# Cross-attention reads its input transposed, TensorE sends only the row means across, and the feed-forward keeps its sums as runs of 112

**Profiler page.** One profiled execution on the slowest core, in us unless ns is written; L12 is line 12 of the kernel. 1 busy time (PEld: TensorE's weight loads), 2 busy tenths in 40 slices (PEclk: granted clock), 3 DMA queues, 4 the chain that ended last, 5 costly groups with the idle time before them and its releaser, 6 DMA issues.

```text
span 2681.2 us, 40543 instructions
## 1 busy us (share of the span) xinstructions
PE 2611.7 (97%) x13464; PEld 2314.0 (86%) x13464; DVE 1794.2 (67%) x3464; ACT 1046.1 (39%) x2037; POOL 663.9 (25%) x479
## 2 busy tenths in 40 slices
PE   6999998999999899999999999999999999999999
PEld 3888887999999788888888888887888888888887
DVE  4878864777777576666656665677665666566656
ACT  3566653666666432323222232223333223222321
POOL 0011112000010142333232323224323232323231
PEclk8999998999999899999999999999999999999999
DMA  7788878000100222111111112154111111211122
GB/s 246 249 261 252 257 236 284 24 24 24 38 32 1 85 72 72 49 63 55 53 66 60 59 48 71 48 181 154 57 60 60 63 55 48 71 49 63 55 71 79
DMA packets 90790, 254.48 MB, mean 95 GB/s; under 512 B 9334, under 2 KB 33878, under 8 KB 90686
## 3 DMA queue, kind: packets, MB, share of 16 engines
q1 hardware_dynamic: 85054, 227.44, 26.0%
q0 software_dynamic: 5632, 25.69, 2.7%
HBM read 218.98 MB, written 34.12 MB: 94 GB/s over the span
## 4 chain that ended last, share of the span: by engine, by line
PE 64%; DMA 1%; DVE 1%; issue 0%; ACT 0%; POOL 0%; SPq 0%; DVEq 0%; ACTq 0%
PE ps_d L1250 23%; PE ps_w L1228 10%; PE ps_x L1228 10%; PE ps_y L1228 10%; PE ps_z L1228 10%; DMA wd_raw<-in_w_down 1%; DMA out<-out_acc 0%; PE ps_w L1236 0%; PE ps_y L1236 0%; PE ps_z L1206 0%; DVE wd L1407 0%; PE ps_y L1206 0%; DVE w L1403 0%; PE ps_x L1206 0%; DVE ffn_tmp L1415 0%
## 5 line engine op out<-in xcount | busy, mean ns | idle before, releaser
L1250 PE MATMUL ps_d<-wd,hid 128*128 128x512 f32 x2688 | 616.4, 390 | 2.6 <-issue 2.6
L1250 PEld LDWEIGHTS ps_d<-wd,hid 128*128 128x128 f32 x2688 | 504.5, 188 | 107.6 <-issue 3.0
L1168 POOL TENSOR_TENSOR w_raw<-w_raw,ln 128x1024 f32<-128x1024 f32 x128 | 241.6, 1909 | 851.9 <-DMA w_raw<-in_w_up 512.3
L1446 DVE TENSOR_TENSOR out_acc<-ps_d,out_acc 128x512 f32<-128x512 f32 x448 | 308.6, 689 | 164.7 <-PE ps_d L1250 160.7
L1309 ACT ACTIVATE wd<-wd_raw 128x1024 fp32r<-128x1024 f32 x64 | 67.9, 1061 | 584.9 <-PE ps_d L1250 467.9
L1403 DVE TENSOR_TENSOR w<-w_raw,w 128x512 fp32r<-128x512 f32 x257 | 197.7, 770 | 24.9 <-ACT w L1304 24.9
L1304 ACT ACTIVATE w<-w_raw 128x512 fp32r<-128x512 f32 x257 | 157.0, 623 | 101.9 <-POOL w_raw L1168 86.0
L1322 ACT ACTIVATE gate<-gate 128x448 f32<-128x448 f32 x128 | 74.0, 578 | 274.7 <-DVE gate L1415 274.7
L686 POOL TENSOR_TENSOR w_raw<-w_raw,s_tmp 128x512 f32<-128x512 f32 x65 | 86.3, 1328 | 312.8 <-DVE w L1403 312.1
L427 PE MATMUL ps_s<-z_first 128*112 128x376 f32 x768 | 143.4, 342 | 9.4 <-DVE z_first L252 4.2
L427 PEld LDWEIGHTS ps_s<-z_first 128*112 128x112 f32 x768 | 132.6, 179 | 12.9 <-DVE z_first L252 6.8
(11 more groups left out here) (236 smaller groups left out, 5054.6 us busy)
## 6 DMA issues: line engine op xcount, KB each, us to landing
w_raw<-in_w_in SPq DMA_DIRECT2D x66, 512.0 KB, 4.2
w_raw<-in_w_up SPq DMA_DIRECT2D x64, 512.0 KB, 4.2
wd_raw<-in_w_down SPq DMA_DIRECT2D x64, 512.0 KB, 5.1
ctT_raw<-in_ctxT SPq DMA_DIRECT2D x64, 375.0 KB, 7.2
ctx_raw<-in_ctx SPq DMA_DIRECT2D x40, 512.0 KB, 7.9
zT_dram<-z_last POOLq DMA_DIRECT2D x16, 896.0 KB, 5.4
z_first<-zT_dram SPq DMA_DIRECT2D x16, 896.0 KB, 11.5
xa<-in_x SPq DMA_DIRECT2D x16, 448.0 KB, 8.2
```

The costliest lines, as they stand in the source:

```text
L1168: nc.gpsimd.tensor_tensor(raw[:, i], raw[:, i], keep["ln2"][:].unsqueeze(2).to_broadcast([P, DC, P]), ALU.mult).then_inc(weights.scaled, 1)
L1250: last = nc.tensor.matmul(ps_d[(2 * k + at) % 4][:], hid[:, g, u, j * P:(j + 1) * P], wd[:, g, v, h * 512:(h + 1) * 512], start=(g == 0 an ...
L1446: nc.vector.tensor_tensor(part, ps_d[(2 * k + at) % 4][:], part, ALU.add).then_inc(added, 1)
```

**Timings so far.**

| what | value |
|---|---|
| time, median of 3 runs | 2686.37 us (2684.72 to 2691.14) |
| profiled execution, its own time | 2682.99 us |
| its span | 2681.2 us |
| PE (TensorE matmul) busy | 2611.7 us, 97% |
| PEld (TensorE weight load) busy | 2314.0 us, 86% |
| DVE (VectorE) busy | 1794.2 us, 67% |
| ACT (ScalarE) busy | 1046.1 us, 39% |
| POOL (GpSimd) busy | 663.9 us, 25% |
| mean granted TensorE clock, share of full | 0.988 |
| DMA, whole kernel | 254.48 MB, mean 95 GB/s |

**Computes.**

```python
def _layernorm(x, eps=1e-05):
    m = jnp.mean(x, axis=-1, keepdims=True)
    v = jnp.var(x, axis=-1, keepdims=True)
    return (x - m) / jnp.sqrt(v + eps)

def cross(h, ctx, mask):
    scores = jnp.einsum('bsd,bmd->bsm', h, ctx) / 32.0
    scores = jnp.where(mask[:, None, :], scores, -1e30)
    return jnp.einsum('bsm,bmd->bsd', softmax(scores), ctx)   # zero for a batch without valid rows

x = x + cross(_layernorm(x), ctx_2048, mask)
y = _layernorm(x)
h = rmsnorm(y, ln2_w)
gate = silu(h @ W_in.T + 0.1 * tanh(attention(rmsnorm(y, ln1_w)) @ A) * (h @ A) @ B)
return x + y + (gate * (h @ W_up.T)) @ W_down.T
```

**Change tried.** The host lays out a second copy of the input, transposed, and the kernel loads it tile by tile into `xT` (two buffers of 448 KB). The eight transposes of the normalised rows are gone. TensorE transposes the row means alone, broadcast over 128 columns, which puts each row's mean along the free axis on all partitions; VectorE subtracts that from the transposed tile, and ScalarE and VectorE split the result. The reciprocal root of the variance goes into the scale of the operation that reads the scores. The mean transpose stands between the readout and the small product. The loop of cross-attention's loads over the batches is unrolled. In the feed-forward, `tz` is laid out so that the 448 moving columns of one chunk lie as four runs of 112.

```diff
                 sp.dma_start(keep["xa"][:, j, :], dram["x"][j * TS:(j + 1) * TS, :]).then_inc(keep["xa_in"][j], 16)
+                sp.dma_start(keep["xT"][:, j], dram["xT"][j]).then_inc(keep["xT_in"][j], 16)
             first.load(sp, chunks=range(first.RING))
             sp.wait_ge(b_out, 96)
...
@@ -290,6 +290,7 @@
         ve = sb("ve", [TS, 3])
         std = sb("std", [TS, 3])
         rstd = sb("rstd", [TS, 3])
+        x_scale = sb("x_scale", [TS, 2])
         res_scale, res_bias = sb("res_scale", [TS, 1]), sb("res_bias", [TS, 1])
         ps_s = pb("ps_s", [P, 2, 512])
...
             def load_xa(t):
-                wait_alone(sp, xn_ready, t.count() - 2, passed["sp"])
+                wait(sp, xst_ready, t.count(2) - 4)
                 sp.dma_start(xa[:, t.par, :], dram["x"][bass.ds(t.index * TS, TS), :]).then_inc(xa_in[t.par], 16)
+                wait(sp, xnT_lo, t.count() - 2)
+                sp.dma_start(xT[:, t.par], dram["xT"][bass.ds(t.index, 1)].rearrange("o p c n -> p (o c) n")).then_inc(xT_in[t.par], 16)
 
             def load_xb(t):
...
             first.load(sp, chunks=range(first.RING, DC))
             batch(0, False)
-            with sp.Fori(1, B - 1) as b:
-                batch(b, False)
-            batch(B - 1, True)
+            for b in range(1, B):
+                batch(b, b == B - 1)
             wait(sp, wvx_lo, 2)
             weights.load(sp, 0, ("wk", "wq"), 0, None)
...
@@ -431,14 +433,6 @@
                             prob_transposed()
                 elif tm1 is not None:
                     prob_transposed()
-                if t1 is not None:
-                    wait(pe, xn_ready, t1.count())
-                    wait(pe, v_lo, t1.count() - 4)
-                    wait(pe, ha_ready, t1.count() - 4)
-                    for c in range(DC):
-                        last = nc.tensor.transpose(ps_t[1][:, c // 4, (c % 4) * TS:(c % 4 + 1) * TS],
-                                                   xn[:, c * P:(c + 1) * P], keep["ident"][0:TS, 0:TS])
-                    last.then_inc(xT_done, 1)
                 if tm2 is not None:
                     wait(pe, z_ready, tm2.count())
                     wait(pe, pT_lo, tm2.count() + 1 if tm1 is not None else NT)
@@ -457,10 +451,16 @@
                                 last = nc.tensor.matmul(ps_r[0:TS, h, :], pT[rows_of(m), u, m, :], cx[rows_of(m), m, v, h * 512:(h + 1) * 512],
                                                         start=(m == 0 and i == 0), stop=(m == MC - 1 and i == 2))
                         last.then_inc(cx_used, 1)
+                if t2 is not None:
+                    wait(pe, xmv_ready, t2.count())
+                    wait(pe, xc_ready, t2.count() - 1)
+                    nc.tensor.transpose(ps_t[1][:, 1, 0:TS], x_mv[:, 0:1].to_broadcast([TS, P]),
+                                        keep["ident"][0:TS, 0:TS]).then_inc(mean_done, 1)
                 if tm2 is not None:
                     wait(pe, wvx_lo, 2)
                     wait(pe, zT_lo, tm2.count())
-                    wait(pe, xnT_lo, tm2.count() + 3 if t1 is not None else NT)
+                    wait(pe, v_lo, tm2.count() - 1)
+                    wait(pe, ha_ready, tm2.count() - 1)
                     for c in range(DC):
                         for i, (u, v) in enumerate(PASSES):
                             last = nc.tensor.matmul(ps_t[1][0:TS, 0, 0:VW], zT[:, u, c, :], keep["wvx"][:, v, c, :],
@@ -493,9 +493,9 @@
                     nc.scalar.activation(pT[:, 0].rearrange("p (a b) t -> p a (b t)", a=2),
                                          ps_t[0][:, :, 0:3 * TS], ACT.Copy).then_inc(pT_hi, 1)
                 if t1 is not None:
-                    wait(act, xT_done, t1.count())
+                    wait(act, xc_ready, t1.count())
                     wait(act, ctT_used, (t1.count() - 1) * DC)
-                    nc.scalar.activation(W4(xnT, 0), T4(ps_t[1]), ACT.Copy).then_inc(xnT_hi, 1)
+                    nc.scalar.activation(xnT[:, 0], xT[:, t1.par], ACT.Copy).then_inc(xnT_hi, 1)
                 if start:
                     first.split_high(act, 0, range(3, DC))
...
@@ -559,9 +559,12 @@
                     nc.vector.tensor_scalar(res_scale[:], rstd[:, 0:1], 1.0, None, ALU.add).then_inc(rsb_ready, 1)
                     nc.vector.tensor_scalar(res_bias[:], mv[:, 0:1], rstd[:, 0:1], -1.0, ALU.mult, ALU.mult).then_inc(rsb_ready, 1)
                 if t1 is not None:
-                    wait(dve, xT_done, t1.count() - 1)
-                    nc.vector.tensor_scalar(xn[:], xa[:, t1.par, :], x_mv[:, 0:1], rstd[:, 2:3],
-                                            ALU.subtract, ALU.mult).then_inc(xn_ready, 1)
+                    wait(dve, low_ready, t1.count() - 2)
+                    nc.vector.tensor_scalar(x_scale[:, t1.par:t1.par + 1], rstd[:, 2:3], -CROSS_SCALE, None, ALU.mult).then_inc(xsc_ready, 1)
+                    wait(dve, mean_done, t1.count())
+                    wait(dve, xT_in[t1.par], (t1.batch + 1) * 16)
+                    nc.vector.tensor_tensor(xT[:, t1.par], xT[:, t1.par], ps_t[1][:, 1, 0:TS].unsqueeze(1).to_broadcast([P, DC, TS]),
+                                            ALU.subtract).then_inc(xc_ready, 1)
                 odd = t is not None and t.par == 1
                 start = t is None and t1 is not None
                 if start:
@@ -574,7 +577,7 @@
                                             pT[:, 0].rearrange("p (a b) t -> p a (b t)", a=2).bitcast(F32), ALU.subtract).then_inc(pT_lo, 1)
                 if t1 is not None:
                     wait(dve, xnT_hi, t1.count())
-                    nc.vector.tensor_tensor(W4(xnT, 1), T4(ps_t[1]), W4(xnT, 0).bitcast(F32), ALU.subtract).then_inc(xnT_lo, 1)
+                    nc.vector.tensor_tensor(xnT[:, 1], xT[:, t1.par], xnT[:, 0].bitcast(F32), ALU.subtract).then_inc(xnT_lo, 1)
                 if start:
                     first.split_low(dve, 0, range(3, DC))
                 if odd:
@@ -583,10 +586,11 @@
                     wait(dve, ctT_used, t.count() * DC)
                     wait(dve, bias_ready, t.batch + 1)
                     wait(dve, bias_pad, 1)
+                    wait(dve, xsc_ready, t.count())
                     wait_alone(dve, pT_done, t.count() - 2, passed["dve"])
                     nc.vector.tensor_tensor_reduce(out=prob[:, t.par, 0:MP].rearrange("p (a m) -> p a m", a=2),
                                                    in0=ps_s[0:TS, :, 0:MH], in1=bias[:].rearrange("p (a m) -> p a m", a=2),
-                                                   scale=-CROSS_SCALE, scalar=FAR, op0=ALU.add, op1=ALU.min,
+                                                   scale=x_scale[:, t.par:t.par + 1], scalar=FAR, op0=ALU.add, op1=ALU.min,
                                                    accum_out=low[:, t.par:t.par + 1]).then_inc(low_ready, 1)
                 if tm2 is not None:
...
                     wait(dve, xst_ready, t2.count(2))
-                    wait_alone(dve, xn_ready, t2.count() - 1, passed["dve"])
+                    wait(dve, mean_done, t2.count() - 1)
                     nc.vector.bn_aggr(x_mv[:], x_stats[:]).then_inc(xmv_ready, 1)
                     wait(dve, xmv_ready, t2.count())
...
         half_w = sb("w_half", [P, 2, KH, P], F32R)
-        tz = sb("tz", [P, 3, 2, KH, BW], F32R)
+        tz = sb("tz", [P, BT, 3, 2, KH, TS], F32R)
         s_tmp = weights.s_tmp
...
 
         def moving(j, u, c):
             if j in (2, 4, 5):
-                return tz[:, (None, None, 1, None, 0, 2)[j], u, c, :]
+                return tz[:, :, (None, None, 1, None, 0, 2)[j], u, c, :]
             t, k = ((0, 0), (0, 1), None, (1, 0), None, None, (1, 1))[j]
...
         def t_place(i, u, c):
-            return quadrant(1, u, c) if i == T3 else four(tz[:, i, u, c, :])
+            return quadrant(1, u, c) if i == T3 else tz[:, :, i, u, c, :]
...
             keep["xa"] = isb("xa", [TS, 2, D])
+            keep["xT"] = isb("xT_raw", [P, 2, DC, TS])
+            keep["xT_in"] = [inner.enter_context(nc.semaphore(f"xT_in{i}")) for i in range(2)]
             keep["xa_in"] = [inner.enter_context(nc.semaphore(f"xa_in{i}")) for i in range(2)]
             first = Context(nc, dram, isb, lambda n: inner.enter_context(nc.semaphore(n)),
...
         "x": a["x"].reshape(T, D),
+        "xT": a["x"].reshape(NT, TS, DC, P).transpose(0, 3, 2, 1),
         "ctx": np.pad(a["ctx_2048"], ((0, 0), (0, MP - M), (0, 0))),
```

More of the change, by code:

```diff
@@ L264, in cross @@
         LATE = 5
-        xa, xa_in = keep["xa"], keep["xa_in"]
+        xa, xa_in, xT, xT_in = keep["xa"], keep["xa_in"], keep["xT"], keep["xT_in"]
         ctT, ctT_lo, ctT_used = first.parts, first.lo, first.used
@@ L270, in cross @@
         xb = sb("xb", [TS, 2, D])
-        xn = sb("xn", [TS, D])
         flat = lambda z: z[:].rearrange("p t o c n -> p (t o c n)")
@@ L302, in cross @@
         cx_hi, cx_lo, cx_used = (sem(n) for n in ("cx_hi", "cx_lo", "cx_used"))
```

(4 more changed lines are left out.)

**After the run.** New time over old: 1.0018, so close to no change.

The kernel became slower: 2691.71 us median (2687.45 to 2695.86, 20 runs) against 2686.44 us (2683.97 to 2691.14, 20 runs). The ratio is 1.0018, 95% interval 1.0012 to 1.0024. The profiled execution of after has a span of 2692.0 us, 10.8 more than that of before; the medians lie 5.3 apart, so the two profiles alone overstate the difference.

What follows compares the result with a forecast made beforehand. The prediction took TensorE to be the limit, so only time taken from it counts. From 2686.4 us it subtracted 6 for cross-attention and 5 for the feed-forward: 2675 us, range 2664 to 2688.

Steps and rivals of the forecast that it cites:

- cross-attention 6 us faster: Cross-attention: about 9 us saved by dropping the input transposes, less 3.5 us at the start, nets 6 us.
- the step that turned the sign: the start: Start of cross-attention: two added input blocks queue ahead of the first context chunks, 0.92 MB at 263 GB/s, costing 3.5 us.
- the largest term of the sum: Cross-attention tiles: replacing eight input transposes by one of the means saves 0.66 us a tile, 10.6 over 16, about 9 expected.
- the slack in the tile where that half was ready 0.13 us early: Cross-attention tile: VectorE ends the probabilities' low half at 338.18, TensorE would ask for it at 338.31.
- the rival that I had named as the way to the slower side: Cross-attention: VectorE's longer chain delays z transposes, DMA delays context chunks; without tz gain 2695 us; chance of slower 0.07.
- late context chunks by the added traffic: Cross-attention: the added DMA traffic delays the context chunks, about 1 us a batch.
- VectorE moves up by over 1 us a tile: Cross-attention tiles: the input's split no longer waits for TensorE, so VectorE's later work comes over 1 us earlier a tile.
- the added DMA traffic fits in steady tiles: Steady cross-attention tiles: 0.46 MB more per tile fits, the DMA share going from 0.82 to about 0.88.
- the feed-forward: Feed-forward matmuls reading tz: runs of 112 could save 8 to 10 us over four banks; half counted, 5 us.

**Why the prediction was wrong.**

I forecast 2675 us and faster; the kernel took 2691.7, 5.3 us slower than before (2686.4). I had cross-attention 6 us faster; to the first key product of the self-attention it took 10.9 us longer (443.4 against 432.5), nearly all of it at its start. The main cause of the slower time is the order of TensorE's program there. The transposes of the row means of tiles 1 and 2 stand ahead of the scores of tiles 0 and 1, and VectorE produces those means only behind all the context splits or behind the eviction of the scores. TensorE runs its program in order, so it stood idle for 15.5 us ahead of one transpose of 0.45 us, with 10.8 us of scores behind it that began 10.2 us later than before. The first readout began at 85.3 us where it had begun at 75.4, 9.9 us late. With only those two transposes moved behind or into the scores it began at 76.1, and the kernel took 2684.8 us instead of 2691.7, level with the kernel before (ratio 0.9992, 0.9983 to 1.0001). These 6.9 us alone would not outweigh the 8 us that the feed-forward gained; that nothing of the gain is left has two more reasons, the saving in the steady tiles, which did not come, and a longer self-attention.

Point by point:

- **Wrong, the step that turned the sign: the start.** It lost 9.9 us. I charged it 3.5 us for two more blocks ahead of the context's loads, and asked only about bytes. The loads cost little: with the means moved, the first readout came 0.7 us later than before. What I never did was walk the pipeline's fill, where there is no earlier work to hide a wait and where VectorE's order for tile 1 differs from the steady one.
- **Wrong, the largest term of the sum: about 9 us of the 10.6 for eight transposes in each of 16 tiles.** The steady tiles gave none of it (342.1 us against 341.1). The time between groups of z transposes fell from 21.66 to 21.24 us in one tile of a batch and rose from 22.35 to 23.02 in the other. In that other tile the eight transposes had been filler: while they ran, VectorE finished the low half of the probabilities, at 361.15 us where TensorE without them would have asked at 360.65. So 0.5 of their 0.76 us could not be saved there, and the trace of before showed it. I had read the slack in the tile where that half was ready 0.13 us early, and took it for both. The tile in which the context is split ends with VectorE behind: half of the rival that I had named as the way to the slower side. Its other half, late context chunks by the added traffic, was not borne out. With the means moved and the subtraction put behind that low half too, the waits fell from 7.2 to 0.2 us and the kernel took 2681.0 us, 3.9 less than with the means moved alone; other waits, for the context's splits, grew (2.5 to 7.1 us).
- **Half right: VectorE moves up by over 1 us a tile.** The split of the input did follow the probabilities' split sooner, but in the context tile the chain ahead of it (context chunks, reciprocal, z, then the 1.08 us subtraction in place of 0.81) did not.
- **Right: the added DMA traffic fits in steady tiles.** The share rose from 0.82 to 0.87 where I had 0.88, and with the means moved and an eighth of the added bytes the kernel was no faster (2686.3 against 2684.8 us).
- **Right mechanism, size halved too much: the feed-forward.** I saw 8 to 10 us in the slower matmuls that read the sums, and counted half since I could not tell shape from place. The layout alone gives 8 us by the ratio (0.9970, 0.9958 to 0.9981; the medians are 2677.5 and 2687.3 us). The buffer kept its size, and its reads fell from 369 to 366 ns, next to 365 for the reads of the input in the same shape.
- **Not foreseen: the self-attention**, whose code did not change, took 466.8 us in after and 461.6 in before; all four profiles with the new cross-attention and GpSimd's full scaling have 466.0 to 466.8 us, both with the old one 461.6. VectorE's scaling of the probabilities collided with GpSimd's scaling of the weights in a worse phase; with seven eighths of that GpSimd work left out, both kernels took 461.3 us there. How far this separates the medians stays open, since that cut made the kernel before faster by as much (4.3 us) as the changed one (4.5). The Trainium skill, page "SBUF — State Buffer", section "Who interferes with whom", says that a VectorE scaling like this one (`tensor_scalar`) can use the port pair that it shares with GpSimd, that the pair is an exclusive lock, and that whichever comes later blocks fully. This trace agrees in the times: two scalings that take 0.52 us by themselves took 3.65, begun 0.2 us after GpSimd's two and ended with them. Which ports they used no run shows.

The sum in the two profiles: +9.9 at the start, +1.0 in the steady tiles (within what identical code spreads), +5.2 in the self-attention, -5.3 in the feed-forward, together the 10.8 us between the spans. The medians are only 5.3 us apart, so some of these terms are smaller in an ordinary execution: the start is worth 6.9 us there and the layout 8. Against the forecast, 9 us of saving are missing, the start cost 6 us more than I charged, the self-attention was not in the sum, and the layout gave 3 us more.

**What to carry to other kernels.**

When an operation moves to an earlier place in an in-order engine's program, walk the fill of the pipeline as well as one steady step: ask at each place what the engine would do otherwise, and when the producer gets there. Work taken from the bounding engine pays only down to the next wait, so read the slack behind it in every kind of tile, here both tiles of a batch; a saving in one can be given back in the other. And when one part of a change gains and another loses, time them apart: here the layout alone took 2677.5 us, less than the whole change with both repairs of cross-attention (2681.0).

**What the hardware showed that I had not expected.**

- Reading the sums' 448 moving columns as one contiguous run took longer than as four runs of 112: 12 such matmuls took 2.48 us before (1502.59 to 1505.07) and 2.45 us after (1515.49 to 1517.94), and the records of all 2304 add up to 509.5 us against 502.6 with the layout alone. Matmuls that read the 448 contiguous columns of another buffer, `uT`, had no such excess (362 to 364 ns), which speaks against contiguity as the whole reason; whether it is the place of the chunks does not follow from these runs.
- A VectorE scaling of 112x112 or 112x224 elements, 0.28 to 0.33 us by itself, lasted up to 2.0 us under a GpSimd operation of 1.9 us. Kernels whose self-attention code is identical took 461.6 us there (two profiles) or 466.0 to 466.8 (four), by what ran ahead of it.
